# Zero matmuls in the lead-in, split weights matmuls, and paired contractions in column halves

### What does this kernel compute?

```python
# layer 0, per edge: weights from 64 edge scalars, messages, sums by target
hid = silu(edge_scalars @ fc_w1 * _inv(R))
w = hid @ fc_w2 * _inv(FC_HID)                   # 224 columns
w1, w2, w3, w4, w5 = split(w, [64, 128, 160, 192])
m_s1 = w1 * es * e0;  ...                        # es, ev = features of edge_src
agg_s = segment_sum(mid_s, edge_dst, n) * inv_nn
# layer 1: messages, sums by target, then the update of each node
u0 = einsum('nu,nv,uvw->nw', xs, a0, Wu_ss) * INV64 \
   + einsum('nui,nvi,uvw->nw', xv, a1, Wu_vv) * (INV_SQRT3 * INV32)   # "vector products"
u1 = einsum('nu,nvi,uvw->nwi', xs, a1, Wu_sv) * INV_SQRT2048 \
   + einsum('nui,nv,uvw->nwi', xv, a0, Wu_vs) * INV_SQRT2048
```

### What does the change do?

In the fused pass the weights of a pair become two matmuls of 64 rows and 224 columns, one for each tile, into two PSUM banks that every pair uses; the matmul of a pair waits for the products of the pair before. The value loads of a group's offsets move from the group's start to two steps ahead of it. In the lead-in one or three matmuls on zeros stand ahead of each group. In the last stage contractions run two at a time, one into each half of the columns of `total`, up to three operations behind the product, with six product buffers instead of three; the two halves are added by the matmul that turns the total (`stack` is two identities on top of each other); and `turn_sums` and `turn_total` stand behind `copy_rows` and before the contraction and the fill, instead of at the end of the operation, with `TURNS` and `TOTAL_AT` one later.

```diff
-                    w=ps(layer, "w_ps", [128, 2, 2, 256]),
+                    w=ps(layer, "w_ps", [128, 2, 512]),
...
             def weights(pair):
                 body, p = divmod(pair, 5)
                 pe.wait_ge(s["hid_act"], 2 * body + (1 if p < 3 else 2))
-                if pair >= 2:
-                    pe.wait_ge(s["products"], 2 * (pair - 1))
-                pe.matmul(w[0:TE, pair % 2, :, 0:W5], hid[:, TE * p:TE * p + TE], b["fc2"][:, :, :],
-                          start=True, stop=True).then_inc(s["w_mm"], 1)
+                if pair >= 1:
+                    pe.wait_ge(s["products"], 2 * pair)
+                for t in range(2):
+                    mm = pe.matmul(w[0:TE, t, 0:W5], hid[S * t:S * t + S, TE * p:TE * p + TE],
+                                   b["fc2"][S * t:S * t + S, t, :], start=True, stop=True)
+                mm.then_inc(s["w_mm"], 1)
+
+            def offsets(g):
+                packed = pe.value_load(e["packed_off"][0:1, g:g + 1])
+                return [nc.s_assert_within(packed // 64 ** k % 64, 0, GWIN - WIN) for k in range(G)]
+
+            def fill_wait(n):
+                for _ in range(n):
+                    pe.matmul(turned_ps[:, :], e["zeros_b"][:, 0:128], e["zeros_b"][:, :], start=True, stop=True)
...
             def begin_group(g):
...
                 pe.wait_ge(s["onehots"], g + 1)
-                packed = pe.value_load(e["packed_off"][0:1, g:g + 1])
-                return [nc.s_assert_within(packed // 64 ** k % 64, 0, GWIN - WIN) for k in range(G)]
...
+            off_next = offsets(0)
...
                     if step % G == 0:
-                        off = begin_group(step // G)
+                        if u + 2 < 0:
+                            fill_wait(1 if step % 2 == 0 else 3)
+                        begin_group(step // G)
+                        off = off_next
                     scatter(step, off[step % G])
+                    if step % G == G - 2 and step // G + 1 < NG:
+                        off_next = offsets(step // G + 1)
...
+    PRODS, BEHIND = 6, 2
-    TURNS, TOTAL_AT, CLOSE_AT, WIDEN_AT = {12: 0, 15: 1, 18: 2, 21: 3}, 9, 10, 9
+    TURNS, TOTAL_AT, CLOSE_AT, WIDEN_AT = {13: 0, 16: 1, 19: 2, 22: 3}, 10, 10, 9
-        prod = sb_in(ctx, "prod", [128, 3, NC])
+        prod = sb_in(ctx, "prod", [128, PRODS, NC])
+        stack = sb_in(ctx, "stack", [128, S])
...
                     for b in range(blocks(c)):
-                        mm = pe.transpose(turned[0:TB, S * b:S * b + S], total_t[at, TB * b:TB * b + TB], ident[at, at])
+                        mm = pe.matmul(turned[0:TB, S * b:S * b + S], total_t[:, TB * b:TB * b + TB], stack[:, :],
+                                       start=True, stop=True)
...
-                def contract(g):
+                def contract_two(g):
                     c, h = divmod(g, OPS)
                     n = TB * blocks(c)
-                    if h == 0 and c >= 2:
-                        pe.wait_ge(q["total_t"], c - 1)
-                    pe.wait_ge(q["prod"], g + 1)
-                    pe.matmul(total[totals(c), 0:n], w_vv[:, h % 8, :], prod[:, g % 3, 0:n], start=(h == 0),
-                              stop=(h == OPS - 1)).then_inc(q["done"], 1)
+                    if h == 0 and c > 0:
+                        pe.wait_ge(q["total_t"], c)
+                    pe.wait_ge(q["prod"], g + 2)
+                    for k in range(2):
+                        mm = pe.matmul(total[S * k:S * k + S, 0:n], w_vv[:, (h + k) % 8, :], prod[:, (g + k) % PRODS, 0:n],
+                                       start=(h == 0), stop=(h + 2 == OPS))
+                    mm.then_inc(q["done"], 2)
...
                         copy_rows(OPS * c + h + 1)
-                        contract(OPS * c + h)
+                        if c > 0 and h == TOTAL_AT:
+                            turn_total(c - 1, fills, turns)
+                            closed += 1
+                        if c + 1 < CHUNKS and h in TURNS:
+                            turn_sums(c + 1, TURNS[h], fills)
+                            turns += 1
+                        if h % 2 and OPS * c + h > BEHIND:
+                            contract_two(OPS * c + h - 1 - BEHIND)
...
-                        if c > 0 and h == TOTAL_AT:
-                            turn_total(c - 1, fills, turns)
-                            closed += 1
-                        if c + 1 < CHUNKS and h in TURNS:
-                            turn_sums(c + 1, TURNS[h], fills)
-                            turns += 1
+                contract_two(OPS * CHUNKS - BEHIND)
...
-                    if g >= 3:
-                        dve.wait_ge(q["done"], g - 2)
+                    if g >= PRODS:
+                        dve.wait_ge(q["done"], g - PRODS + 1)
```

More of the change, by code:

```diff
@@ L164, in build @@
                     msg=sb(layer, "msg", [TE, MSGS, MSG]),
-                    acc=ps(layer, "acc", [128, 4, 4, GWIN]), w=ps(layer, "w_ps", [128, 2, 2, 256]),
+                    acc=ps(layer, "acc", [128, 4, 4, GWIN]), w=ps(layer, "w_ps", [128, 2, 512]),
                     hm=ps(layer, "hid_ps", [128, 512]),
@@ L819, in products @@
                 dve.tensor_tensor(msg[:, to:to + 2, 0:2 * S].rearrange("p t (w c) -> p t w c", w=2),
-                                  w[0:TE, pair % 2, :, 0:2 * S].rearrange("p t (w c) -> p t w c", w=2),
+                                  w[0:TE, :, 0:2 * S].rearrange("p t (w c) -> p t w c", w=2),
                                   spread(gathered[:, slot:slot + 2, 0:S], 2, 2), ALU.mult)
@@ L824, in products @@
                         msg[:, to + t, 2 * S:MSG].rearrange("p (i w c) -> p i w c", i=3, w=3),
-                        spread(w[0:TE, pair % 2, t, 2 * S:W5].rearrange("p (w c) -> p w c", w=3), 1, 3),
+                        spread(w[0:TE, t, 2 * S:W5].rearrange("p (w c) -> p w c", w=3), 1, 3),
                         spread(gathered[:, slot + t, S:C].rearrange("p (i c) -> p i c", i=3), 2, 3),
@@ L1244, in update_stage @@
     q = sems("upd_", "loaded0 loaded1 sums0 sums1 chain a_wide turned a_t m y drained rep prod done "
-                     "total_t total terms halved quartered reduced y_halved y_reduced summed out stored0 stored1")
+                     "stacked total_t total terms halved quartered reduced y_halved y_reduced summed out stored0 stored1")
     NB, OPS = 4, 24
@@ L1293, in all_loaded @@
                 engine.wait_ge(loaded[c % 2], CHUNK_LOADS * ((c - 1) // 2 + 1))
-        def totals(c):
-            return slice(S * (c % 2), S * (c % 2) + S)
         with nc.Block() as block:
@@ L1395, in total_rows @@
                     n = TB * blocks(c)
-                    act.activation(total_t[totals(c), 0:n], total[totals(c), 0:n], ACT.Copy).then_inc(q["total_t"], 1)
+                    act.activation(total_t[:, 0:n], total[:, 0:n], ACT.Copy).then_inc(q["total_t"], 1)
                 def scale(n, pair):
@@ L1421, in _ @@
                             scale(NB * c + b, FILLS[at][1])
-                        if h == 0 and c > 0:
+                        if h == BEHIND - 1 and c > 0:
                             total_rows(c - 1)
@@ L1446, in turn_total @@
                     pe.wait_ge(q["total_t"], c + 1)
+                    pe.wait_ge(q["stacked"], 1)
                     pe.wait_ge(q["terms"], 3 * fills)
                     pe.wait_ge(q["a_t"], turns)
-                    at = totals(c)
                     for b in range(blocks(c)):
-                        mm = pe.transpose(turned[0:TB, S * b:S * b + S], total_t[at, TB * b:TB * b + TB], ident[at, at])
+                        mm = pe.matmul(turned[0:TB, S * b:S * b + S], total_t[:, TB * b:TB * b + TB], stack[:, :],
+                                       start=True, stop=True)
                     mm.then_inc(q["total"], 1)
@@ L1576, in product @@
                     dve.wait_ge(q["rep"], g + 1)
-                    if g >= 3:
-                        dve.wait_ge(q["done"], g - 2)
-                    dve.tensor_tensor(prod[:, g % 3, 0:n], rep[:, 0:n], a_v[:, c % 2, h // 8, 0:n], ALU.mult) \
+                    if g >= PRODS:
+                        dve.wait_ge(q["done"], g - PRODS + 1)
+                    dve.tensor_tensor(prod[:, g % PRODS, 0:n], rep[:, 0:n], a_v[:, c % 2, h // 8, 0:n], ALU.mult) \
                         .then_inc(q["prod"], 1)
@@ L1603, in _ @@
                 product(0)
+                dve.tensor_tensor(stack[:, :], ident[:, 0:S], ident[:, S:2 * S], ALU.add).then_inc(q["stacked"], 1)
                 for c in range(CHUNKS):
```

### Where does the old version spend its time?

The page is one execution under the profiler, slowest core; times in us unless marked ns, Lnnn a source line. Parts: engine busy times, 40 slices in busy tenths (PEclk is TensorE's granted clock), DMA queues, the critical chain, the costliest instruction groups (busy, mean ns, idle before and its releaser), DMA issues. The chain is left out here.

```text
span 3850.4 us, 69855 instructions
## 1 busy us (share of the span) xinstructions
PE 3109.3 (81%) x16216; PEld 2051.0 (53%) x16382; DVE 2411.9 (63%) x5801; ACT 1836.2 (48%) x6535; POOL 2971.5 (77%) x2003
## 2 busy tenths in 40 slices
PE   7778787777788878888777887777875888898987
PEld 4467666666666666666666666666652222222222
DVE  4347555555555555555555555555553888898887
ACT  4224433343334333334333333443333888888886
POOL 1237888888888888888888888888875888888887
PEclk9989888888888887788888888887856999999998
DMA  8426555555555555555555555555564111111010
GB/s 229 132 68 127 113 113 112 113 115 108 116 112 112 111 116 113 105 111 115 115 111 110 112 114 113 113 112 114 114 111 77 26 36 32 36 36 42 26 31 15
DMA packets 418707, 369.60 MB, mean 96 GB/s; under 512 B 84920, under 2 KB 373345, under 8 KB 418064
## 3 DMA queue, kind: packets, MB, share of 16 engines
q0 software_dynamic: 159552, 136.26, 24.4%
q1 hardware_dynamic: 255216, 216.53, 21.2%
q10 hardware_dynamic: 3552, 12.34, 0.8%
HBM read 238.50 MB, written 126.42 MB: 95 GB/s over the span
## 5 line engine op out<-in xcount | busy, mean ns | idle before, releaser
L765 POOL DMA_INDIRECT sums<-msg_late,idx_now x831 | 1363.1, 1640 | 267.9 <-issue 215.3
L753 POOL DMA_INDIRECT gathered<-table,src_i x831 | 848.5, 1021 | 403.2 <-issue 293.7
L1126 PEld LDWEIGHTS acc<-hot,msg 128*96 128x96 f32 (+1 forms) x6680 | 861.2, 202 | 493.5 <-issue 480.0
L1126 PE MATMUL acc<-hot,msg 128*96 128x64 f32 (+1 forms) x6680 | 867.4, 283 | 212.5 <-issue 146.5
L1022 ACT ACTIVATE msg_late<-msg_ps 128x160 f32<-128x160 f32 x831 | 249.9, 301 | 1319.3 <-PE msg_ps L1152 1234.7
L819 DVE TENSOR_TENSOR msg<-w_ps,gathered 128x256 f32<-128x256 f32 x418 | 177.2, 424 | 990.2 <-DMA gathered<-table,src_i 698.2
L1407 ACT ACTIVATE y_terms<-ym,sums_in 125x64 f32<-125x64 f32 x3200 | 682.7, 466 | 126.0 <-PE ym L1485 125.4
L1152 PE MATMUL msg_ps<-window,turned_sb 80*128 80x160 f32 x1662 | 489.9, 383 | 29.4 <-ACT turned_sb L1028 24.2
L1109 PE MATMUL w_ps<-fc,hid 128*128 128x448 f32 x836 | 495.8, 682 | 0.6 <-ACT hid L1006 0.6
L1145 PE MATMUL turned_ps<-same,hot_late 128*80 128x128 f32 x1662 | 379.4, 316 | 0.0
L1343 POOL TENSOR_TENSOR half<-terms 125x1024 f32<-125x1024 f32 x100 | 235.6, 2356 | 138.4 <-DVE terms L1548 131.2
(11 more groups left out here) (191 smaller groups left out, 4348.1 us busy)
## 6 DMA issues: line engine op xcount, KB each, us to landing
src_rows<-in_src SPq DMA_DIRECT2D x167, 320.0 KB
window<-maps SPq DMA_DIRECT2D x831, 50.0 KB
maps<-maps SPq DMA_DIRECT2D x50, 390.6 KB
es<-in_edge_t SPq DMA_DIRECT2D x84, 192.0 KB
gathered<-table,src_i POOLq DMA_INDIRECT x831, 2.6
sums<-msg_late,idx_now POOLq DMA_INDIRECT x831
sums<-zeros ACTq DMA_DIRECT2D x24, 500.0 KB, 4.4
es<-in_edge_t SPq DMA_DIRECT2D x84, 128.0 KB
```

What stands on the lines that cost most here:

```text
L753: pool.indirect_dma_start(gathered[:, n % BT, :], None, d["table0"][:, :], bass.IndirectOffsetOnAxis(ap=e["src_i"][:, n:n + 1], axis=0)) \
L765: pool.indirect_dma_start(d["sums1"][t % TABLES][:, :], bass.IndirectOffsetOnAxis(ap=e["idx_now"][:, g % 3, k:k + 1], axis=0), msg_late[:, ...
L1126: mm = pe.matmul(acc[0:m, c, :, ds(off, WIN)], msg[:, n % MSGS, col:col + m], hot[:, g % 2, k, 1:5, :], start=False, stop=(k == G - 1), sk ...
```

### How fast was the old version?

| | |
|---|---|
| median of 3 runs | 3846.34 us (3845.99 to 3855.2) |
| profiled execution | 3852.2 us, span 3850.4 us |
| granted TensorE clock, mean | 0.856 |
| granted clock, 2900 to 2950 us (end of the fused pass) | 0.50, PE busy for 14.65 of 50 us |
| PE busy | 3109.3 us (81%) |
| GpSimd (POOL) busy | 2971.5 us (77%) |
| VectorE (DVE) busy | 2411.9 us (63%) |
| ScalarE (ACT) busy | 1836.2 us (48%) |

### What happened to the run time?

Change in run time: +4.0%.

The kernel after takes 4001.38 us (3996.0 to 4007.52, four runs) against 3846.16 us, the median of the kernel before with a fourth run: the ratio is 1.040, with a 95% interval of 1.0376 to 1.0424. The forecast was 3780 us. The profiled execution took 4003.99 us, with a span of 4002.2 us and a mean granted TensorE clock of 0.773 instead of 0.856.

The account below looks back on a forecast made before the run. GpSimd was taken to bound the middle stage, TensorE the lead-in, and VectorE with TensorE the last stage. 3846 us less 17 (lead-in) and 50 (last stage) gave 3779, predicted as 3780 us, range 3735 to 3825.

Parts of the forecast that it names:

- Middle stage: Middle stage of the fused pass: GpSimd's indirect transfers bound it, so cheaper weights and the single weights buffer move 0 us.
- Lead-in: Start of the fused pass, at TensorE's pace: cheaper weights (20 us) and earlier value loads (up to 14) gain 17 us.
- the halving for the loop through evacuation and products: Lead-in: only half of 34 us counted, 17 us, because the group's evacuation and VectorE's products stay in the loop.
- Last stage: Last stage: paired contractions save about 0.55 us per operation, 165 us of TensorE's time, of which 50 us is gained.
- a floor of 12%: Last stage: VectorE, as busy as TensorE, lets the floor fall only 12% of some 840 us; half taken, 50 us.
- The other side: Last stage: TensorE, less busy with more pauses, is granted half speed; kernel ends near 3950 us; chance of slower 0.06.

### Why was the prediction wrong?

The cause of the slowdown is the order of ScalarE's list in the last stage, which the prediction put at nothing: it has no term for the moved turns. In that stage TensorE turns (transposes) pieces of the sums into a PSUM bank, ScalarE copies them out, and the next matrix that TensorE makes for VectorE, the vector matrix, overwrites the bank. The change raises the operation numbers of the turns by one, and both engines read that table. For TensorE the turn stays nearly where it was; for ScalarE the copy moves behind 16 scales (its products of 64 PSUM columns with one number per node) of 0.215 us each, and TensorE then waits 3.4 us for it, 48 times, 165.3 us in all. With the copy alone put back ahead of the scales the changed kernel took 3821.32 us instead of 4001.38. With only that copy moved behind the scales the kernel before took 4054.97 us instead of about 3850. ScalarE works its list strictly in order, as the trace shows: the copy begins 2.5 us after the turn has ended, when the scales have run. The Trainium skill, "Perfetto Trace Analysis", section "Tensor Engine Instruction (MATMUL, LD_WEIGHTS)", says that ScalarE and VectorE are strict FIFO and that TensorE's queue has only a limited reorder, in which it can pull weight loads ahead. For ScalarE this trace agrees.

Point by point:

- Middle stage (700 to 1500 us and on), where the prediction expected GpSimd to set the pace and put the change at 0 us: held. GpSimd issues 490 transfers in 800 us before and after, with TensorE at a clock of 0.84 or 0.75 and with one weights tile instead of two.
- Lead-in, 17 us of a possible 34 (cheaper weights and earlier value loads): right in its mechanism, too small. With the change in the fused pass alone, and the last stage of before, the kernel took 3818.95 us, 31 us less. The weights took 0.74 us per pair instead of 1.27, and the value loads' pauses of 14.0 us went as read. The mis-sized term is the halving for the loop through evacuation and products: the 31 us are nearly the whole sum. The clock may have its part in them, which the prediction did not count: from 120 to 280 us it was 0.87 in the kernel before and 0.99 with that part in. How much of the 31 us the clock or the zero matmuls bring was not tried.
- Last stage, 50 us gained from paired contractions: this is the step that failed, twice. The prediction took half of a floor of 12% because TensorE and VectorE were both busy for 620 of 700 us. The contraction did fall, from 1.10 to 0.67 us, and to 0.61 with the copy in its old place, where 0.55 was expected. But with the copy in its old place the stage took 854 us, where it takes 850 us with single contractions: no gain. TensorE's saving turned into waits for VectorE's products, 131.8 us against 72.0 us in 600 us. Small matmuls in the short waits that are left raised the clock from 0.89 to 0.93 and brought 4 us. That TensorE is busy for 89% of a stretch did not mean that its time was the stage's; the terms, halvings, scales and products of the other three engines, each 84 to 88% busy in the kernel before, wait for each other through buffers of which several exist once (`terms`, `half`, `y_half`). Which of their waits sets the length was not isolated. With the pairs in and the turns at their old operations and places the kernel took 3838.85 us, 20 us more than with single contractions. The second failure is the late copy, 180 us. With the copy in its old place the changed kernel would have met the stated range of 3735 to 3825 us, at 3821.32, but by luck: 31 us from the lead-in and nothing from the last stage, instead of 17 and 50.
- The other side: the prediction named it as a TensorE that is granted half speed because it is less busy and pauses more, with 3950 us. Its 3950 us does not follow from its own figures: half of 530 us of work taking nearly twice as long adds some 265 us to 3779 us, which is over 4040 us. The lower clock did come (0.82 instead of 0.96 in the last stage), but as an amplifier of the waits. With the waits for the copy filled by small matmuls the kernel took 3911.99 us: of the 180 us, 89 went with the filler and 91 stayed. With the copy in its old place, and the clock at 0.89, the kernel took 3821.32 us, so less work on TensorE did not by itself make the loss.

A contraction soon after such a pause takes 1.94 us, with the granted clock at 0.50, and one in the middle of work 1.06. The Trainium skill, "TensorE: Matmul & The Clock Gate", section "Part 1: The HAM clock gate", describes two levels, 1.2 and 2.4 GHz, of which activity releases the higher; by that rule the near doubling is expected, and the trace agrees.

### What carries over to other kernels?

When a change shifts an operation number that several engines read, write down the order of each engine's own list around it, before and after: the same shift can leave one engine's order as it is and move another's work behind something long. A bank that one engine must empty before another may write it again ties the two lists together, and the copy belongs at the head of the emptier's list. Ask of a cheaper instruction which engine would be waited for next; when several engines are over 84% busy and interlocked, a saving on one of them may be worth nothing until another is relieved as well.

### What did the runs show of the hardware?

- The price of a pause lies in its length and in the slower work after it. 48 waits of TensorE, 165.3 us in all, cost 180 us; with TensorE kept busy on throwaway matmuls in them, they cost 91 us, although the awaited copy came no earlier in ScalarE's list. The granted clock rose from 0.82 to 0.93 with that.
- The clock can fall after a pause as well as in it: behind one wait of 3.45 us TensorE still worked for 1.1 us at 1.00 and then for over 3 us at 0.50; in the wait before, it fell before TensorE resumed.
- The granted clock did not decide where TensorE was not the limit: the middle stage ran at the same pace at 0.84 and at 0.75, and the last stage with paired contractions took 854 us at 0.89 and 850 us at 0.93.
- Two matmuls of 128 rows in the two column halves ran together: four instructions of 500 columns, on f32, took 1.06 us, where two took 1.05 us before.
